# A two-layer sandwich on eight cores: projection slots that follow the arriving x, eight PSUM banks in the output projection, reordered stage borders, a last tile in quarters

## The chip, the cores and the metric

The kernel runs on the eight cores of one Trainium2 chip. Each core computes one of the eight batch entries (2048 rows of 2048 elements) and the cores exchange nothing. The time is device microseconds of the slowest core; lower is better.

## The reference, cut to what matters

```python
def _L0_attn_ref(x, W_q, W_kv, W_o):          # 16 heads of 128, per batch entry
    q = (x @ W_q.T).reshape(B, S, H, hd)
    kv = (x @ W_kv.T).reshape(B, S, H, hd)
    qf = _l2_normalize_complex(jnp.fft.fft(q, axis=-1))
    kvf = _l2_normalize_complex(jnp.fft.fft(kv, axis=-1))
    kvf = jnp.cumsum(kvf, axis=1)             # over the sequence
    values_hat = jnp.fft.ifft(qf * kvf, axis=-1).real
    return values_hat.reshape(B, S, D) @ W_o.T

def _L0_ffn_ref(x, W, b, lora_A, lora_B, gate_w, gate_b):
    base = x_flat @ W.T + b
    logits = x_flat @ gate_w.T + gate_b       # 8 experts, rank 16
    topk_logits, topk_idx = jax.lax.top_k(logits, 2)
    gates = jax.nn.softmax(topk_logits, axis=-1)
    ...                                       # the two chosen experts' A, B products, gated and summed
    return base + lora_update

x = x + _layernorm(_L0_attn_ref(_layernorm(x), W_q, W_kv, W_o))
x = x + _layernorm(_L0_ffn_ref(_layernorm(x), ...))   # x is [8, 2048, 2048] float32
```

## The kernel before

A core has three stages. Weights and x are float32 in memory and are cast to bf16 by the transfers that GpSimd issues (its queue is called POOL's in the profile); SyncE (SP) issues the others. Every engine executes its own list in the order in which the Python code appends to it (`Lane`), with waits on semaphores between the lists. Nothing is planned automatically: the order in the code is the order on the engine, for the DMA queues too.

**Stage 1, projection and mixing.** `slots` lists 64 slots (s, b): s is one of 16 sets of weights (even: W_kv of a pair of heads, odd: W_q of the same pair) and b one of four blocks of 512 sequence rows. For each set two strips of 128 rows (`raw_load`, four buffers RAW in turn) are loaded, `center` subtracts each row's mean (a sum on ScalarE, the shift on VectorE; it takes the place of the first layernorm's mean), and `fold_w` multiplies a strip by the Fourier matrix PHIT in four groups of four 128-column matmuls (PSUM banks 4 to 6 in turn; `fold_evac` copies a group out on ScalarE), so that the projection gives the spectrum at once. `project` then does a slot's 32 matmuls of 512 columns (2 parts r, 16 chunks c) into banks 0 and 1 for even slots, 2 and 3 for odd ones. Work on other things is mixed in after the n-th matmul (`fills`). x comes transposed, in four blocks of 4 MB (as float32), each in four transfers, in the order: strips of set 0, x block 0, strips of set 1, blocks 1 and 2, strips of set 2, block 3. Sets 0 and 1 are computed block by block as x comes; from slot 8 on each set runs over its four blocks.

After a slot: `evacuate` (ScalarE, PSUM to KT or QT), `square` (VectorE), `norm` (one TensorE matmul with BONES, after matmul 24 of the next slot), `invert` (ScalarE, logarithm and exponential), `normalize` (VectorE). When a set is complete, `long_piece` takes one queued piece per slot on VectorE: two scans (the cumulative sum, reads KT, writes KC) after an even set, two pairs of products (write VH) after an odd one; slot 8 takes two. `evacuate` waits until the scans have read KT. In slots with b of 2 or 3, `fold_o` folds W_o by the inverse transform and stores it; it is reloaded in four quarters (`wo_landed`, over XT's blocks) when the last slots have used x.

**Stage 2, output projection.** 16 tiles of 128 rows: `out_mm(t, nn, chunks)` does the 16 matmuls of a quarter nn. `early` are chunks 0 to 13, `late` 14 and 15 (the last pair of heads, ready last). `ybank` gives a tile's four quarters four of banks 0 to 5. `attn_norm` (layernorm and residual) and `next_norm` (the second layer's normalized input, transposed by a DMA into VH) run on VectorE; the bank is free after the multiply-add of `attn_norm`. One row strip of W per tile is loaded by `w_load`.

**Stage 3, second layer.** For each tile: `lora_head` (16 matmuls of 136 columns into bank 6, then the router's small operations on VectorE), `lora_turn` (a transpose in bank 7), four quarters of `ffn_mm` and `lora_mm`, then `ffn_half` (bias and statistics, two per tile) and `ffn_norm` on VectorE, and a 1 MB store from SP. The bias is loaded by SP behind the last transpose.

## Time and profile before

| what | value |
|---|---|
| time, median of 3 runs | 1047.61 us (1044.85 to 1070.08) |
| the profiled execution | 1045.74 us |
| its span on the slowest core (core 6) | 1044.0 us |
| spans of cores 0 to 7 | 1037.4, 1042.2, 1037.0, 1040.3, 1042.0, 1035.7, 1044.0, 1037.3 us |
| granted TensorE clock, all cores | 0.980 to 0.984 |
| busy: TensorE, VectorE, ScalarE, GpSimd | 95%, 56%, 33%, 5% |

The span runs from the first to the last instruction of a core; the device time is a little longer. Names of engines: PE is TensorE's matmuls, PEld its weight loads, DVE VectorE, ACT ScalarE, POOL GpSimd, SP SyncE. L358 is line 358 of the kernel. A clock of 1.00 is 2.4 GHz, 0.50 is 1.2 GHz.

### The profile page before, as it was taken

The page shows a single profiled execution, that of the slowest core. Times are in us where ns is not written, and L with a number is a line of the kernel's source. Part 1 is how long each engine was busy: PE and PEld are TensorE (multiplying, and loading weights), DVE is VectorE, ACT ScalarE, POOL GpSimd, SP SyncE. Part 2 cuts the span into 40 slices and gives each one's busy share as a digit, 9 for nine tenths or more (in the row PEclk, how much of TensorE's full clock was granted, in tenths as well). Part 3 has the DMA queues.
Part 4 walks back from the last instruction along what each step waited for, and adds up shares of the span by engine and source line. Part 5 has one row for each costly group of instructions (what it writes and reads, how often), then busy time and mean ns, then how long its engine had stood idle before and what let it go on. Part 6 is the DMA issues. An engine that isn't in the chain of part 4 may idle for free.

```text
span 1044.0 us, 13983 instructions; the slowest of 8 cores (1035.7 to 1044.0 us)
## 1 busy us (share of the span) xinstructions
PE 989.9 (95%) x5072; PEld 470.0 (45%) x5072; DVE 582.9 (56%) x834; ACT 344.9 (33%) x578; POOL 52.8 (5%) x102
## 2 busy tenths in 40 slices
PE   3899899999999999999988899999988999999995
PEld 1345344444444444444433344444434444444442
DVE  0124655455654456655465576666764557557555
ACT  3455566676667755555320000000000000000000
POOL 4000000000000000000001000000100000000000
PEclk9899999999999999999999999999998999999998
DMA  8994356555555322220286888788885132232221
GB/s 133 171 171 67 68 84 114 106 101 85 92 108 101 67 35 41 41 42 1 85 238 98 118 183 146 149 156 144 179 154 167 61 121 99 83 121 98 85 101 81
DMA packets 64659, 112.22 MB, mean 107 GB/s; under 512 B 37072, under 2 KB 45264, under 8 KB 61904
## 3 DMA queue, kind: packets, MB, share of 16 engines
q0 software_dynamic: 14112, 51.42, 32.8%
q1 hardware_dynamic: 50480, 59.91, 19.6%
q8 instruction: 41, 0.67, 0.2%
q14 instruction: 26, 0.21, 0.1%
HBM read 120.79 MB, written 33.55 MB: 148 GB/s over the span
## 4 chain that ended last, share of the span: by engine, by line
PE 88%; DMA 5%; DVE 3%; ACT 1%; DVEq 1%; issue 1%; POOL 0%; SPq 0%; ACTq 0%; POOLq 0%
PE PS L358 41%; PE PS L769 20%; PE PS L596 19%; PE PS L289 2%; DMA WK<-wq 2%; DMA VH<-WK 2%; PE PS L392 1%; PE PS L313 1%; PE PS L724 1%; PE PS L776 1%; DVEq L81 1%; DMA XT<-bias 1%; DVE WK L418 0%; DVE WK L630 0%; ACT WK L259 0%
## 5 line engine op out<-in xcount | busy, mean ns | idle before, releaser
L358 PE MATMUL PS<-XT,WK 128*128 128x512 bf16 x2048 | 487.6, 383 | 1.9 <-ACT WK L273 1.9
L358 PEld LDWEIGHTS PS<-XT,WK 128*128 128x128 bf16 x2048 | 197.0, 99 | 221.4 <-issue 10.1
L596 PE MATMUL PS<-XT,VH 128*128 128x512 bf16 x1024 | 224.9, 383 | 7.0 <-DVE WK L630 7.0
L769 PE MATMUL PS<-WK,VH 128*128 128x512 bf16 x896 | 207.8, 385 | 3.7 <-DVE WK L630 3.7
L596 PEld LDWEIGHTS PS<-XT,VH 128*128 128x128 bf16 x1024 | 100.9, 99 | 130.6 <-issue 12.6
L385 DVE TENSOR_TENSOR WK<-WK 128x1024 bf16<-128x1024 bf16 x64 | 44.3, 692 | 169.9 <-ACT WK L377 169.9
L769 PEld LDWEIGHTS PS<-WK,VH 128*128 128x128 bf16 x896 | 87.5, 99 | 106.7 <-issue 8.9
L608 ACT ACTIVATE SM<-SM 128x1 f32<-128x1 f32 x48 | 14.2, 295 | 275.9 <-DVE SM L620 113.2
L273 ACT ACTIVATE WK<-PS 128x512 bf16<-128x512 f32 x128 | 74.3, 593 | 56.5 <-PE PS L289 54.7
L785 DVE TENSOR_TENSOR XT<-PS,XT 128x1024 f32<-128x1024 f32 x32 | 39.2, 1225 | 71.3 <-PE PS L755 51.1
L377 ACT ACTIVATE WK<-PS 128x1024 bf16<-128x1024 f32 x64 | 65.6, 1024 | 18.9 <-DVE WK L418 7.4
L418 DVE TENSOR_TENSOR_SCAN WK<-WK,SM 128x2048 bf16<-128x2048 bf16 x16 | 70.7, 4423 | 1.3
L289 PE MATMUL PS<-PHIT,WK 128*128 128x128 bf16 x512 | 51.5, 230 | 19.4 <-DVE WK L263 15.3
L259 ACT ACTIVATE WK<-WK 128x2048 bf16<-128x2048 bf16 x32 | 60.9, 1903 | 20.0 <-DMA WK<-wq 11.0
L401 ACT ACTIVATE WK<-PS 128x512 f32<-128x512 f32 x64 | 38.2, 597 | 88.0 <-PE PS L392 86.9
L289 PEld LDWEIGHTS PS<-PHIT,WK 128*128 128x128 bf16 x512 | 40.7, 103 | 48.0 <-issue 21.8
L618 DVE BATCH_NORM_STATS2 SM<-PS 128x6 f32<-128x512 f32 x64 | 41.2, 688 | 34.3 <-PE PS L596 34.3
L261 DVE TENSOR_SCALAR SM<-SM 128x1 f32<-128x1 f32 x32 | 4.9, 154 | 90.1 <-ACT WK L259 89.1
L273 ACT ACTIVATE VH<-PS 128x512 bf16<-128x512 f32 x64 | 37.8, 591 | 33.4 <-PE PS L313 32.6
L411 DVE TENSOR_TENSOR WK<-WK 128x1024 bf16<-128x1024 bf16 x64 | 43.8, 685 | 1.6 <-ACT WK L404 1.6
L404 ACT ACTIVATE WK<-WK 128x512 bf16<-128x512 f32 x64 | 40.4, 631 | 9.4 <-issue 0.8
L791 DVE BATCH_NORM_STATS2 SM<-XT 128x6 f32<-128x512 f32 x64 | 41.2, 685 | 2.9
(65 smaller groups left out, 568.8 us busy)
## 6 DMA issues: line engine op xcount, KB each, us to landing
out<-XT SPq DMA_DIRECT2D x16, 1024.0 KB, 4.8
WK<-wkv POOLq DMA_DIRECT2D x16, 512.0 KB, 6.1
XT<-xt POOLq DMA_DIRECT2D x16, 512.0 KB, 39.1
WK<-wq POOLq DMA_DIRECT2D x16, 512.0 KB, 6.0
WK<-wot POOLq DMA_DIRECT2D x16, 512.0 KB, 6.5
wos<-VH SPq DMA_DIRECT2D x32, 256.0 KB, 6.9
XT<-wos SPq DMA_DIRECT2D x4, 2048.0 KB, 9.8
WK<-x POOLq DMA_DIRECT2D x16, 512.0 KB, 8.2
```

The costliest lines, as they stand in the source:

```text
L259: t_sum = act.mark(lambda e: e.activation(RAW[i], RAW[i], AF.Identity, accum_out=SUM[k]))
L273: tok = act.mark(lambda e: e.activation(dst, src, AF.Identity))
L289: return e.matmul(bank(b, k * 128, (k + 1) * 128), RAW[i][:, c * 128:(c + 1) * 128], PHIT[:, :], start=True, stop=True)
L358: return e.matmul(bank(bk + r), WF[s % 3][:, c * 256 + r * 128:c * 256 + (r + 1) * 128], XT[:, b * 8192 + c * 512:b * 8192 + (c + 1) * 512 ...
L377: evac_tok[i] = act.mark(lambda e: e.activation(dst, src, AF.Identity))
L385: dve.do(lambda e: e.tensor_mul(sq.rearrange("p (r t) -> p r t", r=2), src, src))
L411: inv_free[i % 2] = dve.mark(lambda e: e.tensor_mul(t, t, inv))
L418: tok = dve.mark(lambda e: e.tensor_tensor_scan(KC[:, r * 2048:(r + 1) * 2048], KT[:, r * 2048:(r + 1) * 2048], zb, 0.0, ALU.add, ALU.add))
L596: return e.matmul(bank(bk), VH[:, c * 2048 + t * 128:c * 2048 + (t + 1) * 128], XT[:, nn * 8192 + c * 512:nn * 8192 + (c + 1) * 512], star ...
L618: dve.do(lambda e, nn=nn: e.bn_stats(ST[:, 6 * nn:6 * nn + 6], bank(ybank(t, nn))))
L769: pe.do(lambda e, c=c: e.matmul(bank(bk), VH[:, c * 2048 + t * 128:c * 2048 + (t + 1) * 128], wchunk(c, nn * 512, (nn + 1) * 512), start=( ...
L791: dve.do(lambda e, k=k, ch=ch: e.bn_stats(ST[:, 6 * ch:6 * ch + 6], y[:, k * 512:(k + 1) * 512]))
```

## The change

- **Loads.** The four strips of sets 0 and 1 are loaded first, then x blocks 0 (in eight parts) and 1, then the strips of set 2 and blocks 2 and 3. The small constants except PHIT are issued by SP only when block 0 has landed.
- **Start.** Each strip's centring is put one strip ahead of its folds, and the folds' copies alternate between ScalarE and VectorE.
- **Slots 0 to 7.** The two slots of a block are computed together: `part(i, k)` does the chunks of part k of one slot, and the two slots take turns with the arriving parts. The folds of set 2 go between parts of blocks 2 and 3. norm(6) and the centring of set 3's first strip come behind block 3; the folds of set 3 in slot 8 start after matmul 14, every fifth.
- **KT2.** Set 2's spectrum goes to a buffer of its own (in VH, chunks 10 and 11). Slot 8 takes one long piece.
- **First border.** `ybank` uses all eight banks; the first group of tile 0 is put ahead of norm(63) and what follows it; the early groups are (0,0) to (0,3) and (1,0).
- **Second border.** Tile 0's first two early groups come ahead of its router head, router 1 comes behind all of tile 0, tile 1's first quarter ahead of tile 0's expert matmuls, and `ffn_half(0, 0)` behind those. `fbank` keeps the six banks of before.
- **Last tile.** Its second half is added and measured by quarters, ScalarE shifts three of the four quarters of the residual, and four stores of 256 KB take the place of one of 1 MB.

```diff
+    KT2 = VH[:, 10 * 2048:12 * 2048]
...
-    t_bones = l_const[1].start(sp, BONES[:, :], bones_d.ap())
-    t_sgn = l_const[2].start(sp, SGN, sgn_d.ap())
-    t_psi = l_const[3].start(sp, PSI[:, :], psi_d.ap())
-    t_ident = l_const[4].start(sp, IDENT[:, :], ident_d.ap())
-    t_gb = l_const[5].start(sp, GBB, gb_d.ap())
...
+    NPART = [8, 4, 4, 4]
+    l_xt = [[Landing(nc, "xt%d_%d" % (b, k)) for k in range(NPART[b])] for b in range(4)]
...
+    def fold_evac(b, t_mm, dst, src, lane):
+        lane.wait(t_mm)
+        if lane is act:
+            tok = act.mark(lambda e: e.activation(dst, src, AF.Identity))
+        else:
+            tok = dve.mark(lambda e: e.tensor_copy(dst, src))
         bank_free[b] = tok
...
+        lane.wait(wf_free[s % 3])
+        wf_ready[s].append(fold_evac(b, tok, dst, src, lane))
...
+    def project(i, order, fills):
+
 
         s, b = slots[i]
         bk = 2 * (i % 2)
-        order = [(r, c) for r in range(2) for c in range(NCH)]
-        if s < 2:
-            order = [(r, c) for c in range(NCH) for r in range(2)]
-        fills = list(fills)
+        fills = sorted(fills, key=lambda f: f[0])
         pe.wait(*wf_ready[s])
         pe.wait(bank_free[bk], bank_free[bk + 1])
-        tok = None
         for n, (r, c) in enumerate(order):
-            if s < 2 and c % 4 == 0:
-                pe.wait(xt_landed[b][c // 4])
+            if s < 2:
+                pe.wait(xt_landed[b][c * NPART[b] // NCH])
 
             def mm_r(e, c=c, bk=bk, r=r):
                 return e.matmul(bank(bk + r), WF[s % 3][:, c * 256 + r * 128:c * 256 + (r + 1) * 128],
                                 XT[:, b * 8192 + c * 512:b * 8192 + (c + 1) * 512],
                                 start=(c == 0), stop=(c == NCH - 1))
-            if n == 31:
-                tok = pe.mark(mm_r)
+            if (r, c) == (1, NCH - 1):
+                slot_done[i] = wf_free[s % 3] = block_last[b] = pe.mark(mm_r)
...
+    def spec(s):
+
+        if s == 2:
+            return KT2
+        return KT if s % 2 == 0 else QT
...
-        act.wait(slot_done[i], kt_free[0] if s % 2 == 0 else qt_free[0])
+        act.wait(slot_done[i])
+        if s != 2:
+            act.wait(kt_free[0] if s % 2 == 0 else qt_free[0])
...
-            KC[:, r * 2048:(r + 1) * 2048], KT[:, r * 2048:(r + 1) * 2048], zb, 0.0, ALU.add, ALU.add))
+            KC[:, r * 2048:(r + 1) * 2048], spec(2 * p)[:, r * 2048:(r + 1) * 2048], zb, 0.0, ALU.add, ALU.add))
...
-    raw_load(("w", 0, 0))
-    raw_load(("w", 0, 1))
-    xt_load(0)
-    raw_load(("w", 1, 0))
-    raw_load(("w", 1, 1))
-    xt_load(1)
-    xt_load(2)
-    for a in range(2):
-        center(("w", 0, a))
-    for a in range(2):
+    for job in raw_jobs[:4]:
+        raw_load(job)
+    for b in range(2):
+        xt_load(b)
+
+    first = raw_jobs[:4]
+    center(first[0])
+    for k, job in enumerate(first[:3]):
+        center(first[k + 1])
         for g in range(4):
-            fold_w(("w", 0, a), g)
+            fold_w(job, g, act if g % 2 == 0 else dve)
     raw_load(("w", 2, 0))
     raw_load(("w", 2, 1))
+    xt_load(2)
     xt_load(3)
-
+    sp.wait(xt_landed[0][-1])
+    t_bones = l_const[1].start(sp, BONES[:, :], bones_d.ap())
...
+    def part(i, k, fills=()):
+
+        b = slots[i][1]
+        n = NCH // NPART[b]
+        project(i, [(r, c) for c in range(k * n, (k + 1) * n) for r in range(2)], fills)
+
+
+    for b in range(4):
+        i0, i1 = 2 * b, 2 * b + 1
+        n = NPART[b]
+        strips = []
+        if b == 3:
+            strips = [(lambda g=g: fold_w(("w", 2, 1), g)) for g in range(4)]
+        if b >= 1:
+            evacuate(i0 - 1)
+            square(i0 - 1)
+        part(i0, 0)
+        if b == 0:
+            for g in range(4):
+                fold_w(first[3], g, act if g % 2 == 0 else dve)
+        if b >= 1:
+            norm(i0 - 2)
+            invert(i0 - 2)
+            normalize(i0 - 2)
+        for k in range(1, n):
+            part(i0, k)
+            if strips:
+                strips.pop(0)()
+            part(i1, k - 1)
+            if strips:
+                strips.pop(0)()
+            if b >= 1 and k == 1:
+                norm(i1 - 2)
+                invert(i1 - 2)
+                normalize(i1 - 2)
+            if b == 2 and k >= 2:
+                center(("w", 2, k - 2))
+        evacuate(i0)
+        square(i0)
+        if b == 2:
+            for g in range(2):
+                fold_w(("w", 2, 0), g)
+        part(i1, n - 1)
+        if b == 2:
+            for g in range(2, 4):
+                fold_w(("w", 2, 0), g)
+            raw_load(("w", 3, 0))
+        if b == 3:
+            raw_load(("w", 3, 1))
+            raw_load(("o", 0, 0))
+            raw_load(("o", 1, 0))
+            norm(i0)
+            invert(i0)
+            center(("w", 3, 0))
...
+            first = 14 if i == 8 else 4
+            step = 5 if i == 8 else 8
+            fills += [(first + step * g, lambda g=g: fold_w(fold, g)) for g in range(4)]
...
-        if i == 8:
-            long_piece()
-        if i == 0:
-            for a in range(2):
-                for g in range(4):
-                    fold_w(("w", 1, a), g)
-            raw_load(("o", 0, 0))
-            raw_load(("o", 1, 0))
...
-    norm(last)
-    invert(last)
-    normalize(last)
-    queue_pieces(last)
-    while pieces:
-        long_piece()
-    t_attn = vh_ready[15]
...
-        return 2 * ((2 * t + nn // 2) % 3) + nn % 2
+        return 4 * (t % 2) + nn
...
-    for t, nn in ((0, 0), (0, 1), (0, 2), (1, 0), (1, 1)):
+    out_mm(0, 0, early)
+    norm(last)
+    invert(last)
+    normalize(last)
+    queue_pieces(last)
+    while pieces:
+        long_piece()
+    for t, nn in ((0, 1), (0, 2), (0, 3), (1, 0)):
         out_mm(t, nn, early)
-    for nn in range(3):
+    pool.wait(vh_ready[15], slot_done[last], norm_tok[last % 2], inv_tok[last])
+    x_load(0)
+    x_load(1)
+    for nn in range(4):
         out_mm(0, nn, late)
-    out_mm(0, 3, every)
     attn_norm(0)
...
-            out_mm(1, 1, late)
+            out_mm(1, 1, every)
...
+    def fbank(t, nn):
+        return 2 * ((2 * t + nn // 2) % 3) + nn % 2
...
+    def last_tile_end(t):
+
+
+        y, x1 = Y[t % 3], X1R[t % 3]
+        for ch in (2, 3):
+            cs = slice(ch * 512, (ch + 1) * 512)
+            bk = fbank(t, ch)
+            dve.wait(f_tok[(t, ch)])
+            dve.do(lambda e, cs=cs, bk=bk: e.tensor_add(y[:, cs], bank(bk), BIAS[:, cs]))
+            dve.drain()
+            dve.do(lambda e, cs=cs, ch=ch: e.bn_stats(ST[:, 6 * ch:6 * ch + 6], y[:, cs]))
+        dve.drain()
+        t_rs = rstd(dve.mark(lambda e: e.bn_aggr(MV, ST)), MV[:, 1:2], LV, RS)
+        dve.wait(t_rs)
+        t_nmr = dve.mark(lambda e: e.scalar_tensor_tensor(NMR, MV[:, 0:1], -1.0, RS, ALU.mult, ALU.mult))
+        dve.drain()
+        dve.wait(x1r_landed[t])
+        act.wait(t_nmr, x1r_landed[t])
+        dve.do(lambda e: e.tensor_scalar(x1[:, 0:512], x1[:, 0:512], NMR, None, ALU.add))
+        dve.drain()
+        for ch in range(4):
+            cs = slice(ch * 512, (ch + 1) * 512)
+            if ch > 0:
+                dve.wait(act.mark(lambda e, cs=cs: e.activation(x1[:, cs], x1[:, cs], AF.Identity, bias=NMR)))
+            tok = dve.mark(lambda e, cs=cs: e.scalar_tensor_tensor(
+                y[:, cs], y[:, cs], RS, x1[:, cs], ALU.mult, ALU.add))
+            sp.wait(tok)
+            final.append(l_fin[ch].start(sp, out_d.ap()[t * 128:(t + 1) * 128, cs], y[:, cs]))
...
+    ffn_mm(0, 0, early)
+    ffn_mm(0, 1, early)
     lora_head(0)
-    for t in range(NT):
-        if t == 0:
-            for nn in range(2):
-                ffn_mm(0, nn, early)
-            lora_turn(0)
-            for nn in (2, 3):
-                ffn_mm(0, nn, early)
-                if nn == 2:
-                    for k in range(2):
-                        ffn_mm(0, k, late)
-                        lora_mm(0, k)
-                    ffn_half(0, 0)
-            lora_head(1)
-            for nn in (2, 3):
-                ffn_mm(0, nn, late)
-                lora_mm(0, nn)
-            ffn_half(0, 1)
-            lora_turn(1)
+    ffn_mm(0, 2, early)
+    ffn_mm(0, 3, early)
+    for nn in range(4):
+        ffn_mm(0, nn, late)
+    lora_head(1)
+    lora_turn(0)
+    ffn_mm(1, 0, every)
+    for nn in range(4):
+        lora_mm(0, nn)
+    ffn_half(0, 0)
+    ffn_half(0, 1)
+    ffn_norm(0)
+    x1r_load(3)
+    lora_turn(1)
+    for t in range(1, NT):
+        for nn in range(4):
+            if t == 1:
+                if nn == 0:
+                    ffn_mm(1, 1, every)
+                if nn > 1:
+                    ffn_mm(1, nn, every)
+            else:
+                ffn_mm(t, nn, every)
+            lora_mm(t, nn)
+            if nn == 1:
+                ffn_half(t, 0)
+                if t + 1 < NT:
+                    lora_head(t + 1)
+        if t + 1 < NT:
+            ffn_half(t, 1)
+            lora_turn(t + 1)
+            ffn_norm(t)
+            if t + 3 < NT:
+                x1r_load(t + 3)
         else:
-            for nn in range(4):
-                ffn_mm(t, nn, every)
-                lora_mm(t, nn)
-                if nn == 1:
-                    ffn_half(t, 0)
-                    if t + 1 < NT:
-                        lora_head(t + 1)
-            ffn_half(t, 1)
-            if t + 1 < NT:
-                lora_turn(t + 1)
-        ffn_norm(t)
-        if t + 3 < NT:
-            x1r_load(t + 3)
-    sp.wait(*out_stored)
+            last_tile_end(t)
+    sp.wait(*out_stored, *final)
```

## Rows read from the trace of the kernel before

**Rows 1.** The page's first part: busy us, share of the span, instructions.

```profile
PE 989.9 (95%) x5072; PEld 470.0 (45%) x5072; DVE 582.9 (56%) x834; ACT 344.9 (33%) x578; POOL 52.8 (5%) x102
```

**Rows 2.** The chain that ended last, at 46 us: start, us, what.

```profile
46.67 6.91 PE PS L358 x32
```

**Rows 3.** Windows, 35 to 40 us: busy per engine, granted clock, DMA share, GB/s.

```profile
35.00:40.00 5.00, 3.40 (x23) 2.18 (x24) 0.91 (x2) 4.88 (x9) 1.06 (x2) 0.50 1.02 168
```

**Rows 4.** Timeline, 0 to 48 us: start, us, engine, line, operation [idle before <-releaser].

```profile
20.23 9.92 PE L358 MATMUL PS<-XT,WK 128*128 128x512 bf16 x32 [0.99 <-ACT WK L273]
...
21.87 0.56 POOL L98 DMA_DIRECT2D XT<-xt  x1
...
32.96 1.91 ACT L259 ACTIVATE WK<-WK 128x2048 bf16<-128x2048 bf16 x1 [1.43 <-DMA WK<-wq]
...
39.19 7.26 PE L358 MATMUL PS<-XT,WK 128*128 128x512 bf16 x24 [0.89 <-ACT WK L273]
```

**Rows 5.** DMA issues at 22.0 us: count, KB each, us to landing.

```profile
XT<-xt POOLq DMA_DIRECT2D x1, 512.0 KB, 54.9
```

**Rows 6.** Timeline, 88 to 116 us: the slots after the first scans.

```profile
93.01 1.02 ACT L377 ACTIVATE WK<-PS 128x1024 bf16<-128x1024 f32 x1 [0.36 <-PE PS L358]
...
108.37 1.02 ACT L377 ACTIVATE WK<-PS 128x1024 bf16<-128x1024 f32 x1 [7.44 <-DVE WK L418]
...
110.90 0.38 PE L392 MATMUL PS<-WK,BONES 128*128 128x512 bf16 x1 [4.12 <-DVE WK L387]
...
114.99 1.02 ACT L377 ACTIVATE WK<-PS 128x1024 bf16<-128x1024 f32 x1 [1.11 <-PE PS L358]
```

**Rows 7.** DMA issues of the whole run: two of the small constants.

```profile
SM<-sgn SPq DMA_DIRECT2D x1, 0.5 KB, 8.0
SM<-gb SPq DMA_DIRECT2D x1, 4.0 KB, 17.1
```

**Rows 8.** Timeline, 530 to 600 us: the border to the output projection.

```profile
537.52 0.38 PE L392 MATMUL PS<-WK,BONES 128*128 128x512 bf16 x1 [2.74 <-DVE WK L387]
537.73 22.57 PE L596 MATMUL PS<-XT,VH 128*128 128x512 bf16 x96
...
563.93 27.79 PE L596 MATMUL PS<-XT,VH 128*128 128x512 bf16 x128 [3.63 <-DVE WK L630]
...
588.21 0.81 DVE L646 TENSOR_SCALAR WK<-WK,SM 128x2048 bf16<-128x2048 bf16 x1 [8.72 <-DMA VH<-WK]
...
595.11 30.12 PE L596 MATMUL PS<-XT,VH 128*128 128x512 bf16 x131 [3.40 <-DVE WK L630]
```

**Rows 9.** DMA issues, 530 to 536 us: the fourth quarter of W_o.

```profile
XT<-wos SPq DMA_DIRECT2D x1, 2048.0 KB, 10.6
```

**Rows 10.** Timeline, 769 to 801 us: the border to the second layer.

```profile
769.46 1.11 PE L724 MATMUL PS<-WK,VH 128*128 128x136 bf16 x16
...
774.26 7.53 PE L769 MATMUL PS<-WK,VH 128*128 128x512 bf16 x28 [3.68 <-DVE WK L630]
...
790.49 1.23 DVE L785 TENSOR_TENSOR XT<-PS,XT 128x1024 f32<-128x1024 f32 x1 [8.83 <-DMA XT<-bias]
...
793.01 0.15 DVE L731 TENSOR_TENSOR SM<-PS,SM 128x8 f32<-128x8 f32 x1
...
795.17 0.27 PE L755 MATMUL PS<-IDENT,WK 128*128 128x128 bf16 x1 [3.26 <-DVE WK L745]
795.23 5.98 PE L769 MATMUL PS<-WK,VH 128*128 128x512 bf16 x14
```

**Rows 11.** Timeline, 1030 us to the end: VectorE after the last matmul.

```profile
1032.48 1.22 DVE L785 TENSOR_TENSOR XT<-PS,XT 128x1024 f32<-128x1024 f32 x1 [4.67 <-PE PS L776]
...
1035.15 0.27 DVE L796 BATCH_NORM_AGGREGATE SM<-SM 128x2 f32<-128x24 f32 x1
...
1037.33 2.35 DVE L804 SCALAR_TENSOR_TENSOR XT<-XT,SM 128x2048 f32<-128x2048 f32 x1
```

**Rows 12.** DMA issues, 1039 us to the end: the last store.

```profile
out<-XT SPq DMA_DIRECT2D x1, 1024.0 KB, 3.8
```

More of the change, by code:

```diff
@@ L481, in build_nc @@
+    whole = [(r, c) for r in range(2) for c in range(NCH)]
     for i, (s, b) in enumerate(slots):
+        if s < 2:
+            continue
         fold = cent = out_head = None
-        if s < 2:
-            if i in (5, 6):
-                fold = ("w", 2, i - 5)
-            if i in (4, 5):
-                cent = ("w", 2, i - 4)
-            if i == 7:
-                cent = ("w", 3, 0)
-        else:
-            if b < 2 and s + 1 < NSET:
-                fold = ("w", s + 1, b)
-            if b == 0 and s + 1 < NSET:
-                cent = ("w", s + 1, 1)
-            if b == 3 and s + 2 < NSET:
-                cent = ("w", s + 2, 0)
-            if b >= 2 and s <= 9:
-                out_head = 2 * (s - 2) + b - 2
+        if b < 2 and s + 1 < NSET:
+            fold = ("w", s + 1, b)
+        if b == 0 and s + 1 < NSET:
+            cent = ("w", s + 1, 1)
+        if b == 3 and s + 2 < NSET:
+            cent = ("w", s + 2, 0)
+        if b >= 2 and s <= 9:
+            out_head = 2 * (s - 2) + b - 2
@@ L502, in build_nc @@
         fills = []
         if fold is not None:
-            fills += [(4 + 8 * g, lambda g=g: fold_w(fold, g)) for g in range(4)]
+            first = 14 if i == 8 else 4
+            step = 5 if i == 8 else 8
+            fills += [(first + step * g, lambda g=g: fold_w(fold, g)) for g in range(4)]
         if out_head is not None:
@@ L508, in build_nc @@
             fills.append((16, lambda: center(cent)))
-        if i >= 1:
-            evacuate(i - 1)
-            square(i - 1)
-            fills.append((24, lambda: (norm(i - 1), invert(i - 1))))
-        if i >= 2:
-            normalize(i - 2)
-            queue_pieces(i - 2)
-        if i == 0:
-            for a in range(2):
-                center(("w", 1, a))
-        project(i, sorted(fills, key=lambda f: f[0]))
-        long_piece()
-        if i == 8:
-            long_piece()
-        if i == 0:
-            for a in range(2):
-                for g in range(4):
-                    fold_w(("w", 1, a), g)
-            raw_load(("o", 0, 0))
-            raw_load(("o", 1, 0))
+        evacuate(i - 1)
+        square(i - 1)
+        fills.append((24, lambda: (norm(i - 1), invert(i - 1))))
+        normalize(i - 2)
+        queue_pieces(i - 2)
+        project(i, whole, fills)
+        long_piece()
         if fold is not None and fold[1] + 1 < NSET:
@@ L780, in ffn_half @@
     def ffn_half(t, half):
-        b0 = ybank(t, 2 * half)
+        b0 = fbank(t, 2 * half)
         y = Y[t % 3][:, half * 1024:(half + 1) * 1024]
@@ new lines, in build_nc @@
+    final = []
+    l_fin = [Landing(nc, "fin%d" % i) for i in range(4)]
+    ffn_mm(0, 0, early)
+    ffn_mm(0, 1, early)
+    lora_head(0)
+    ffn_mm(0, 2, early)
[32 more added lines that the diff above has]
+                x1r_load(t + 3)
+        else:
+            last_tile_end(t)
```

38 lines of the change are left out of this document (15 added, 23 removed).

## The prediction

> **What bounds the kernel now.** I read the page's first part, then the chain of waits, then the timeline wherever TensorE stood still. TensorE is busy 95% of the span [rows 1], and in the long middle it runs with no hole: one slot of the projection is 32 matmuls in 6.91 us, 0.216 us each [rows 2]. No other engine and no transfer sets the time there, so the change can win only where TensorE stands or runs at its lower clock. Those places are four: the start, the slot after the first scans, the two stage borders, and the tail behind the last matmul. A matmul of 512 columns takes 0.216 us at 2.4 GHz and 0.427 at 1.2 GHz (the second price is read at the second border, below), so after each hole the second price has to be looked for too. The granted clock at 35 to 40 us is 0.50 [rows 3]; the engine had idled through most of the nine microseconds before 39.
>
> **Start.** Before, the queue carries in steps of 512 KB: two weight strips, x block 0 (four), two strips, block 1, block 2, two strips, block 3, 22 steps. The eighth step lands where its centring begins, at 32.96, the 22nd at 21.87 + 54.9 = 76.8 [rows 4, 5]: 3.13 us a step, so the fourth landed at 20.4. TensorE does 32 matmuls of slot 0 from 20.23 and then has nothing until the strips of steps 7 and 8 are centred and folded; slot 1 starts at 39.19 [rows 4].
> After, all four strips are steps 1 to 4, block 0 is steps 5 to 8 (in eighths: 22.0 to 33.0), block 1 9 to 12, then two strips, block 2 15 to 18, block 3 19 to 22. From the landing of the last strip to the first matmul of its set took 39.19 - 32.96 = 6.2 us; the same chain from 20.4 gives 26.6. Four matmuls have then been done, 252 of slots 0 to 7 are left; before, 224 were left at 39.19. Slot 7 ended at 92.8 (its evacuation starts at 93.01 [rows 6]), so after it ends at 26.6 + 53.6 + 28 x 0.216 + 0.4 (bank 0 is evacuated for 1 us while only four matmuls run) = 86.7. The other work in these slots (norms, folds of set 2) is the same.
> Does x keep up? A block is 64 matmuls, 13.8 us and some 1.1 of norms and folds, and comes in 12.5. TensorE reaches the parts of block 1 from 41 on (36.1 to 45.5 landed), of block 2 at 56, 58, 61.5, 65 (54.9, 58.0, 61.1, 64.3) and of block 3 from 71 (67.4 and later). No wait, but in block 2 a margin of half a microsecond or less; a step that is late by 2 us costs up to 2. Half of the folds' evacuations go to VectorE, which is idle there; I price this at zero (bounds -1 to +1).
> The BONES constants were loaded first and now leave on SP when block 0 has landed, at 33; norm(0) is in TensorE's order at about 42. Beside a full x stream the small loads took 8.0 us (sgn) and 17.1 (gb, with three small loads ahead of it) [rows 7]. BONES is first in its queue now, so 8 is the nearer price: 41, just in time. Taken at 0, at worst 8 us.
> Slots 7 and 8 are new in order: norm(6) comes right behind slot 7's last eight matmuls, 1.7 us after slot 6 ended, and the chain evacuate, square, sum needs 2.74 (the hole before norm(63) [rows 8]): 1.0 us. Behind it on ScalarE stand invert(6), then centring of w(3,0) (1.91 each [rows 4]), then evacuate(7); the first fold of set 3 in slot 8 waits for that centring: its end is some 1.7 us after TensorE comes there (bounds 0 and 3).
> Slot 9 gains: evacuation of slot 8 waited 7.44 us for the scans that read KT, and norm(8) let TensorE stand 4.12 us, then slow [rows 6]. With KT2 that write waits for nothing; one scan only runs per slot, and square(8) is ready well before matmul 24. After: 86.7 + 1.0 + 1.7 + 64 matmuls 13.8 + eight folds and three norms 2.4 = 105.6 for the end of slot 9, which before was 114.8. **Gain 9.2 us.** Later slots have the pattern they had.
>
> **Border to the output projection.** Slot 63 ends at 537.52 - 2.74 = 534.8 (call it E), and the projection's last matmul at 769.5. In between are the 2.74 us before norm(63), 3.63 and 3.40 before two tiles whose banks the VectorE frees late, and slow matmuls: 96 in 22.57 (20.7 at full speed), 131 in 30.12 (28.3), but 128 in 27.79, none lost [rows 8]. After, 14 matmuls (3.0 us) stand ahead of norm(63), which hides its 2.74; eight banks put tile 2's first bank 128 matmuls behind the start, 27.6 us, when tile 0 was complete at 18 and needs 4.5 to release it (before: complete after 92 of the 96 matmuls, 559.4; released at 563.93). What is late next is the weight quarter 3: it is loaded when slot 63 is done and took 10.6 us [rows 9]. The fourth group, moved ahead, reaches it at E + 9.3 rather than E + 16: it stands 1.4 us. The transpose of tile 0 held VectorE until 588.21, 28.8 us after tile 0's last matmul, and the release of a bank followed 6.9 later. After: E + 18.4 + 28.8 + 6.9 = E + 54.1, tile 4 wants it at E + 56.9. No wait. Sum: 1024 x 0.216 + 0.2 + 1.4 = 222.7 against 234.7. **Gain 12.0 us**; without the 1.4, 13.4; with slow clock behind it, 10.
>
> **Border to the second layer.** Holes of 3.68 and 3.26 us, 28 matmuls in 7.53 (6.05) and 14 in 5.98 (0.427 each, for 3.02) [rows 10]: 11.4 us in all. After, tile 0 starts in banks 0 and 1, free since tile 14; the router head wants bank 6, released as before 5.6 us after the last matmul, and comes at 6.05. Weights 14 and 15, loaded at the projection's end, are wanted at 13 us, before at about 16 without a wait; taken at 0 (at most 3). But the bias holds VectorE until 790.49, 21.0 us after the projection's end [rows 10], and that is unchanged: it leaves SP behind the last transpose. From there VectorE has two halves of tile 0, its norm, the first half of tile 1 and router 2: 2.67, 2.67, 4.53, 2.67 [rows 11] and 2.16 (793.01 to 795.17 [rows 10]) = 14.7, ready at 35.7. TensorE wants router 2's turn after 14 + 14 + head + 28 + 8 + head + 16 + 4 + 18 + head + 34 matmuls, 136 x 0.216 + 3 x 1.11 = 32.7. A new hole of 3.0 us, and behind it a slow stretch: after the old holes of 3.3 to 3.7 us that cost 0, 1.8, 1.5 and 3.0, mean 1.6. **Gain 11.4 - 4.6 = 6.8 us.** Before, tile 0 was spread so that VectorE got router 1 in time; the reorder moves the stall one tile on and does not remove all of it.
>
> **Last tile.** From the last matmul to the end: 1032.48 to 1039.68 on VectorE, then 3.8 us of a 1 MB store [rows 11, 12]. By quarters the add and the shift are half and a quarter as long (-0.6, -0.5), the final multiply-add is as long in sum (ScalarE's shifts of later quarters run beside it), and the last store is 256 KB. Its landing is between 3.8 and, by bytes alone, 1.0; I take 2.2. **Gain 2.7 us** (1 to 4).
>
> **Sum.** 9.2 + 12.0 + 6.8 + 2.7 = 30.7. Span 1044.0 - 30.7 = 1013.3, and 1.7 lie around it in the profiled execution (1045.74): 1015. That execution is 1.9 below the median shown, 0.9 above the fastest. This is the slowest core; the others (1035.7 to 1042.2, the table) do the same matmuls and so must have had less of these holes. They gain less and end at about the same place, so the slowest should stay near 1015.
>
> **Rivals.** (a) No new hole at the second border: the bias is there earlier by 3 us on some cores, or the hole leaves the clock alone: 1010 to 1012. For: cores with a span of 1036 had less at this border or the first. (b) The start wins less: x late by a step, or BONES late by up to 8. In block 2 the margin is half a microsecond. With 5 to 8 us lost: 1020 to 1023. (c) The first border keeps a stall, quarter 3 later than 10.6 or the first transpose longer than 18: 3 us and 2 of clock: 1020. (d) The change does not do what it says at the start: the turns of parts bring nothing and slots 0 to 7 end at 92.8 after all: 1015 + 6 = 1021, and with 6 us more lost at BONES or at a border within 2%. (e) **Slower than before**: TensorE now takes x in parts with a wait at each, its clock falls at some and rises late. At 1.2 GHz a matmul costs 0.211 more; of 252, 147 slow ones eat the 31 us, and all of them slow give 1015 + 53 = 1068. The rows speak against it: slot 0 of the old kernel also took parts, of 3.13 us, and came out of the slow level within its 32 matmuls (9.92 us where 6.91 is full speed: some 14 slow [rows 2, 4]). The new parts arrive faster than they are used, so after 27 us there is no wait to fall in.
> The Trainium skill, TensorE: Matmul & The Clock Gate, section HAM oscillation, says that a loop whose matmul groups each wait for a DMA falls back to half clock in each of them. By that rule the whole start would be slow and (e) would happen; in this trace the slow stretches stand behind the holes named above, and in the start no such hole is expected after 27 us.
>
> **Chances.** The forecast, 1012 to 1019: 0.50. (a) and a little less 0.15, (b) 0.14, (c) 0.10, (d) 0.08, (e) 0.03. The range takes in (a) to (c): 1004 to 1026. A difference of 2% (21 us, 1026.7) is about what a measurement of this kernel can tell from none. Faster 0.92, same 0.05, slower 0.03.
>
> **What would show it.** TensorE dense from about 27 us; slot 8 near 88, a hole of 1 to 2 us in it; no hole at slot 9; about 1.4 us of wait for the weights of group (0,3); no wait for banks in the projection; a hole of 3 us at the third router turn with VectorE's multiply as its releaser; four stores at the end. Wrong if TensorE waits for x in block 2, for BONES at 42, or if the clock row shows 0.5 between 30 and 90 us.

## The result, and the profile after

The changed kernel takes 1017.93 us (median of six runs, lowest 1017.02). Against the kernel before, run beside it, the ratio is **0.974, interval 0.971 to 0.977**, which on some 1045 us is 27 us. A second measurement later gave 0.975 (0.973 to 0.977). Ratios leave out executions in which one die ran at a lower clock, the medians given do not. The forecast was 1015 us and 30.7 us less. The profiled execution took 1017.06 us, its slowest core is core 6 again, with a span of 1015.1 (the eight: 1008.6 to 1015.1).

What TensorE waited for on that core (time in all, times, longest), against the holes of before in [rows 6, 8, 10]:

```profile
PE PS L291 <- DVE WK L262: 13.5, 2, 11.9
PE PS L826 <- ACT WK L805: 4.2, 1, 4.2
PE PS L357 <- DMA XT<-xt: 3.2, 2, 2.0
PE PS L291 <- ACT WK L273: 2.9, 3, 1.4
PE PS L634 <- DMA XT<-wos: 1.3, 1, 1.3
```

Of the first row, 11.9 us are the start itself, before anything has been folded, and 1.6 are the first fold of set 3 in slot 8. The bank waits (`DVE WK L630` before) are gone, so is the router's (`DVE WK L745`). New are a wait for ScalarE, waits for x, and one for the output weights. The span divides at two marks, the end of slot 63 and the last matmul of the output projection:

| core 6, us | before | after | gain | forecast |
|---|---|---|---|---|
| to the end of slot 63 | 534.8 | 525.2 | 9.6 | 9.2 |
| output projection | 234.7 | 222.7 | 12.0 | 12.0 |
| second layer, to the start of its last matmul | 262.5 | 257.8 | 4.7 | 6.8 |
| from there to the end | 12.0 | 9.5 | 2.5 | 2.7 |

**The start**, timeline of after from 25 to 106 us, answering to [rows 4, 6]:

```profile
25.48 15.69 PE L357 MATMUL PS<-XT,WK 128*128 128x512 bf16 x68
...
41.02 0.38 PE L396 MATMUL PS<-WK,BONES 128*128 128x512 bf16 x1
...
55.68 1.89 PE L357 MATMUL PS<-XT,WK 128*128 128x512 bf16 x8 [1.99 <-DMA XT<-xt]
...
59.00 1.24 PE L357 MATMUL PS<-XT,WK 128*128 128x512 bf16 x5 [1.22 <-DMA XT<-xt]
...
92.30 0.38 PE L291 MATMUL PS<-PHIT,WK 128*128 128x128 bf16 x4 [1.56 <-DVE WK L262]
...
97.88 1.02 ACT L381 ACTIVATE VH<-PS 128x1024 bf16<-128x1024 f32 x1
...
105.57 1.02 ACT L381 ACTIVATE VH<-PS 128x1024 bf16<-128x1024 f32 x1
```

The dense run begins at 25.48 and not 39.19. The 68 matmuls take 15.69 us where 14.7 is full speed: about five were slow, then the clock was up. TensorE stands for x twice, in block 2; each of the eight cores stands for x there, for 1.5 to 3.2 us in all. The evacuations of slots 8 and 9 write VH (that is KT2) and wait for no scan; slot 9 ends at 105.4, before at 114.8.

**The first border**, timeline from 525 us, answering to [rows 8]:

```profile
525.17 3.19 PE L634 MATMUL PS<-XT,VH 128*128 128x512 bf16 x14
...
528.20 0.38 PE L396 MATMUL PS<-WK,BONES 128*128 128x512 bf16 x1
528.41 6.21 PE L634 MATMUL PS<-XT,VH 128*128 128x512 bf16 x28
...
535.88 79.37 PE L634 MATMUL PS<-XT,VH 128*128 128x512 bf16 x367 [1.26 <-DMA XT<-wos]
```

norm(63) stands for nothing. The one hole is where the fourth group reaches weight quarter 3; behind it no wait follows in the whole projection (the row ends with the view, at 615 us; its 367 matmuls take 0.216 us each).

**The second border**, timeline from 747 us, answering to [rows 10], and the window behind its hole with the granted clock as the third number from the end, answering to [rows 3]:

```profile
767.90 0.22 PE L802 MATMUL PS<-IDENT,WK 128*128 128x128 bf16 x1
...
768.87 1.22 DVE L835 TENSOR_TENSOR XT<-PS,XT 128x1024 f32<-128x1024 f32 x1 [3.03 <-DMA XT<-bias]
...
774.39 0.26 DVE L846 BATCH_NORM_AGGREGATE SM<-SM 128x2 f32<-128x24 f32 x1 [0.43 <-issue]
774.75 0.29 ACT L646 ACTIVATE SM<-SM 128x1 f32<-128x1 f32 x1 [9.75 <-DVE SM L846]
775.24 0.20 ACT L648 ACTIVATE SM<-SM 128x1 f32<-128x1 f32 x1 [0.19 <-issue]
775.35 0.26 ACT L805 ACTIVATE WK<-PS 128x128 bf16<-128x128 bf16 x1
...
775.75 1.01 PE L826 MATMUL PS<-WK 128*128 128x512 bf16 x2 [4.18 <-ACT WK L805]
...
778.37 4.76 PE L819 MATMUL PS<-WK,VH 128*128 128x512 bf16 x14
```

```profile
775.00:784.00 9.00, 8.25 (x37) 4.35 (x38) 6.83 (x13) 0.72 (x4) 0.00 (x0) 0.64 0.47 151
```

Read ScalarE's rows L646 and L805 together. L805 is the copy of router 1's transposed weights, which TensorE's L826 needs. TensorE had made them at 768 (L802), 7 us earlier, but ScalarE executes in the order of the code, and ahead of L805 stands L646, the logarithm of tile 0's norm, idle for 9.75 us until VectorE has tile 0's statistics. TensorE stands 4.18 us; over the 9 us from 775 the mean granted clock is 0.64.

The other cores show how much of this the late bias adds. On four of them (1, 3, 4, 7) VectorE's first addition for tile 0 waits for its matmuls and not for the bias, and TensorE still stands 3.1 us at the same place. Core 6 is the core with the latest bias: its addition starts 1.1 us later than the matmuls allow, and the hole is 1.1 us longer.

**The tail**, timeline and DMA issues, answering to [rows 11, 12]:

```profile
1006.12 0.69 DVE L866 TENSOR_TENSOR XT<-PS,XT 128x512 f32<-128x512 f32 x1 [2.21 <-PE PS L826]
...
1009.80 2.74 DVE L882 SCALAR_TENSOR_TENSOR XT<-XT,SM 128x512 f32<-128x512 f32 x4
```

```profile
out<-XT SPq DMA_DIRECT2D x4, 256.0 KB, 2.3
```

### The profile page after: what moved, and what is told of

Same layout as the page of the kernel before. It is cut to its first block, busy times and chain, and to the rows that moved or that the text cites. A ratio compares the mean times of both kernels' runs of the same rounds, so it can differ in the third digit from the quotient of the medians.

```text
span 1015.1 us, 14019 instructions; the slowest of 8 cores (1008.6 to 1015.1 us)
## 1 busy us (share of the span) xinstructions
PE 979.7 (97%) x5072; PEld 468.3 (46%) x5072; DVE 588.5 (58%) x846; ACT 342.4 (34%) x573; POOL 54.8 (5%) x106
## 4 chain that ended last, share of the span: by engine, by line
PE 89%; DMA 6%; DVE 2%; issue 1%; ACT 1%; DVEq 1%; SPq 0%; POOL 0%; ACTq 0%; POOLq 0%
PE PS L357 40%; PE PS L634 21%; PE PS L819 20%; DMA XT<-xt 4%; PE PS L291 3%; PE PS L771 1%; PE PS L315 1%; PE PS L826 1%; PE PS L396 1%; DMA XT<-wos 1%; DMA XT<-bias 1%; DMA WK<-wkv 1%; ACT WK L258 0%; DVEq L81 0%; SPq L695 0%
## 5 line engine op out<-in xcount | busy, mean ns | idle before, releaser
L357 PE MATMUL PS<-XT,WK 128*128 128x512 bf16 x2048 | 482.6, 380 | 3.2 <-DMA XT<-xt 3.2
L634 PE MATMUL PS<-XT,VH 128*128 128x512 bf16 x1024 | 221.5, 379 | 1.3 <-DMA XT<-wos 1.3
L819 PE MATMUL PS<-WK,VH 128*128 128x512 bf16 x896 | 205.1, 381 | 0.0
L634 PEld LDWEIGHTS PS<-XT,VH 128*128 128x128 bf16 x1024 | 100.1, 98 | 122.3 <-issue 1.7
L389 DVE TENSOR_TENSOR WK<-WK 128x1024 bf16<-128x1024 bf16 x60 | 41.5, 692 | 151.6 <-ACT WK L381 147.6
L646 ACT ACTIVATE SM<-SM 128x1 f32<-128x1 f32 x48 | 14.2, 295 | 270.0 <-DVE SM L682 108.0
L273 ACT ACTIVATE WK<-PS 128x512 bf16<-128x512 f32 x120 | 70.4, 592 | 61.8 <-PE PS L291 60.4
L381 ACT ACTIVATE WK<-PS 128x1024 bf16<-128x1024 f32 x60 | 61.4, 1024 | 29.1 <-PE PS L357 25.7
L422 DVE TENSOR_TENSOR_SCAN WK<-WK,SM 128x2048 bf16<-128x2048 bf16 x14 | 62.0, 4425 | 1.2
L415 DVE TENSOR_TENSOR WK<-WK 128x1024 bf16<-128x1024 bf16 x60 | 41.1, 686 | 17.2 <-ACT WK L408 17.2
L273 ACT ACTIVATE VH<-PS 128x512 bf16<-128x512 f32 x64 | 37.8, 591 | 33.1 <-PE PS L315 32.3
L408 ACT ACTIVATE WK<-WK 128x512 bf16<-128x512 f32 x64 | 40.4, 631 | 8.9 <-DVE VH L449 0.4
## 6 DMA issues: line engine op xcount, KB each, us to landing
out<-XT SPq DMA_DIRECT2D x15, 1024.0 KB, 4.8
```

Of the source, the lines that this page charges most:

```text
L273: tok = act.mark(lambda e: e.activation(dst, src, AF.Identity))
L357: return e.matmul(bank(bk + r), WF[s % 3][:, c * 256 + r * 128:c * 256 + (r + 1) * 128], XT[:, b * 8192 + c * 512:b * 8192 + (c + 1) * 512 ...
L381: evac_tok[i] = act.mark(lambda e: e.activation(dst, src, AF.Identity))
L389: dve.do(lambda e: e.tensor_mul(sq.rearrange("p (r t) -> p r t", r=2), src, src))
L408: inv_tok[i] = act.mark(lambda e: e.activation(INV[i % 2], LNT[i % 2], AF.Exp, scale=-0.5))
L415: inv_free[i % 2] = dve.mark(lambda e: e.tensor_mul(t, t, inv))
```

## The experiments

The open questions were the second border, where the gain was smallest against the forecast, and whether each part earned what the marks give it. All are edits of the changed kernel. Differences are between ratios to the kernel before (changed kernel 0.974), 0.001 being about 1 us. The interval is about plus or minus 1.7 us for an edit and 2 to 3 us for the changed kernel, so by time alone a difference below 3 us is no more than a hint; there the trace has to decide.

### The turn first: whose queue is it?

```diff
-    ffn_norm(0)
-    x1r_load(3)
     lora_turn(1)
+    ffn_norm(0)
+    x1r_load(3)
```

> The changed kernel with lora_turn(1) put ahead of ffn_norm(0), so that ScalarE's copy for router 1 stands ahead of tile 0's logarithm and exponential. Theory Q (the hole of 4.18 us before the expert matmuls of tile 1 is ScalarE's order: the copy stands behind a logarithm that waits for tile 0's statistics): that hole is gone. What is late next is VectorE's router 2, so a hole of about 3.5 us opens at the third router turn; the time falls by 0 to 2 us, to about 1017. Theory P (the prediction's: the bias and VectorE's backlog make the hole, wherever it is): the hole before the expert matmuls stays at about 4 us and the time does not move.

Measured: 1015.88 us, ratio 0.9725 (0.9711 to 0.974). Timeline of this kernel from 772 us:

```profile
772.48 0.59 PE L826 MATMUL PS<-WK 128*128 128x512 bf16 x2
...
784.38 0.35 DVE L792 SCALAR_TENSOR_TENSOR WK<-PS,SM 128x128 bf16<-128x128 f32 x1
...
784.88 0.26 PE L802 MATMUL PS<-IDENT,WK 128*128 128x128 bf16 x1 [3.52 <-DVE WK L792]
```

The wait for ScalarE is gone. Between the two places `lora_turn(1)` passes only work of VectorE, ScalarE and the queues, and it has none on VectorE itself, so what changed is ScalarE's order. In its place is the hole that the prediction had named: the third router turn, released by VectorE's multiply, 3.52 us, with slow matmuls behind it. The time is lower by 1.6 us, no more than a hint. Two limits lay one behind the other, ScalarE's order first.

### Tile 0's norm behind router 2

```diff
-    ffn_norm(0)
-    x1r_load(3)
     lora_turn(1)
...
                     lora_head(t + 1)
+                if t == 1:
+                    ffn_norm(0)
+                    x1r_load(3)
```

with tile 0's statistics in ST3, which is free in this stage.

> As the run with the turn first, and tile 0's norm goes behind router 2 on VectorE (its statistics in a place of their own). Theory Q with VectorE's order as second cause: no hole of more than 0.5 us in the second layer, TensorE never leaves 2.4 GHz there, and the time falls by the hole and the slow matmuls behind it, 4.2 + 3.2 = 7.4 us, to about 1010.5. Theory P (the late bias sets it): a hole of 1 to 4 us stays somewhere at the border, time 1013 to 1017.

Measured: 1012.25 us, ratio 0.9688 (0.9672 to 0.9704), 5.5 us below the changed kernel. The second layer to its last matmul takes 250.7 us (core 3, the slowest) where the changed kernel took 257.8. Window of the slowest core: TensorE busy through all 40 us, at a granted clock of 1.00:

```profile
760.00:800.00 40.00, 40.00 (x225) 19.79 (x224) 25.67 (x53) 3.25 (x13) 0.00 (x0) 1.00 0.48 159
```

So the border's remaining 7.1 us go with the order of two in-order queues. On core 3 the bias did not hold VectorE in this execution; on cores 4 and 6 it did (waits of 3.1 and 2.1 us), and TensorE did not stand there either. With the new order a bias late by this much cost nothing; with the old one it lengthened the hole.

This run also shows how small the margin of the eight banks is: on core 3 TensorE stands 2.03 us for a bank in the projection (`PE PS L634 <- DVE WK L668`), which no core of the changed kernel's first profile does.

### The bias early

```diff
         if t == 15:
             t_bbt = l_bbt.start(pool, BBT, bbt_d.ap())
+            l_bias = Landing(nc, "bias")
+            sp.wait(y_tok[(15, 0)])
+            t_bias = l_bias.start(sp, BIAS, bias_d.ap())
...
-    l_bias = Landing(nc, "bias")
...
-    t_bias = l_bias.start(sp, BIAS, bias_d.ap())
```

> The changed kernel with the bias loaded as soon as quarter 0 of the last tile is done, ahead of the last transpose. Theory P: VectorE starts on tile 0 about 1.3 us earlier (then its matmuls are the last thing it waits for) and the hole before the expert matmuls shrinks from 4.2 to about 2.9; if the bias were the whole cause it would be gone, 1010. Theory Q: shrinks by those 1.3 us only and stays behind ScalarE's logarithm; time lower by 1 to 2 us, about 1016.

Measured: 1017.5 us, ratio 0.9743 (0.9727 to 0.9759): no change clear of noise. What TensorE waited for on its slowest core:

```profile
PE PS L827 <- ACT WK L806: 3.1, 1, 3.1
...
PE PS L820 <- DMA XT<-wt: 1.5, 1, 1.5
```

The hole before the expert matmuls shrank by 1.1 us (1.3 forecast), which is VectorE's earlier start, and the slow matmuls behind it by as much again; 1.5 us are lost: the bias now travels beside weights 14 and 15, and TensorE stands for these. What stays, 3.1 us, is the hole of the cores on which the bias was never late. The bias lengthened the hole and did not make it.

### x block 2 ahead of set 2's strips

```diff
+    xt_load(2)
     raw_load(("w", 2, 0))
     raw_load(("w", 2, 1))
-    xt_load(2)
     xt_load(3)
```

> The changed kernel with x block 2 queued ahead of set 2's strips. If the 3.2 us that TensorE waits in block 2 are the place in the queue, they are gone (block 2 lands 6 us earlier, the strips at 60 to 64 us, wanted at 68): start shorter by 2.5 to 3.2 us, time about 1014.5. Rival: the wait moves to block 3 or to the strips' folds, or a BONES wait takes its place, and the time stays at 1017 to 1018.

Measured: ratio 0.9717 (0.9697 to 0.9736, from two executions), 2.5 us below the changed kernel; the profiled execution took 1014.1 us. By time alone this is a hint. Its waits on the slowest core (core 1):

```profile
PE PS L396 <- DMA BONES<-bones: 1.3, 1, 1.3
...
PE PS L357 <- DMA XT<-xt: 0.3, 1, 0.3
```

The waits for x fall from 3.2 to 0.3. Slot 63 ends at 523.6 on this core, 1.6 earlier than on core 6 of the changed kernel; here BONES takes 1.3 of what was won.

### Six banks again

```diff
     def ybank(t, nn):
-        return 4 * (t % 2) + nn
+        return 2 * ((2 * t + nn // 2) % 3) + nn % 2
...
-    for t, nn in ((0, 1), (0, 2), (0, 3), (1, 0)):
+    for t, nn in ((0, 1), (0, 2), (1, 0), (1, 1)):
...
```

> The changed kernel with the six banks and the early groups of before in the output projection; norm(63) stays behind the first group. If the bank order is what the 12 us of the first border and part of the second were: a hole of 3.6 us returns before tile 1's third group, one of 3.7 us before tile 0 of the second layer, each with up to 2 us of slow matmuls, and the 1.3 us wait for the weights' quarter 3 goes. Time higher by 7 to 12 us, 1025 to 1030. Rival (the order of the groups and norm(63) did it, banks are free in time anyway): higher by less than 3 us.

Measured: 1031.32 us, ratio 0.9849 (0.983 to 0.9868), 11 us above the changed kernel. Waits of its slowest core:

```profile
PE PS L634 <- DVE WK L668: 6.5, 2, 3.6
PE PS L820 <- DVE WK L668: 4.8, 1, 4.8
...
PE PS L827 <- ACT WK L806: 3.1, 1, 3.1
```

The bank waits are back, in the projection (two) and before the second layer. Two things are read from the marks of this run. The projection takes 230.9 us (before 234.7, changed 222.7): of the 12 us, 3.8 come with norm(63)'s new place and 8.2 with the eight banks and the early groups that they allow, which this run took back together. And the second layer, from the projection's last matmul (757.3) to its own (1019.9), takes 262.6, before 262.5: the reorder of the second border without the two extra banks is worth nothing here. The bank wait is even longer, 4.8 us for 3.68 before, because the router head that stood ahead of it has moved behind. What the changed kernel gained there needs banks 0 and 1 to be free, and the new hole has to be taken off it.

### Without KT2

```diff
     def spec(s):
-        if s == 2:
-            return KT2
         return KT if s % 2 == 0 else QT
...
         long_piece()
+        if i == 8:
+            long_piece()
```

> The changed kernel without KT2: set 2 writes KT again, and slot 8 takes both scans. If KT2 is what removed the hole at slot 9: a hole of 4 to 6 us before norm(8) or the evacuation, with about 2 us of slow matmuls, time higher by 6 to 8 us, about 1024. Rival (the earlier start had moved the scans out of the way): no hole, the same time within 1 us.

Measured: 1026.61 us, ratio 0.9804 (0.9787 to 0.9821), 6.5 us above. Timeline, slots 8 and 9:

```profile
106.42 1.02 ACT L379 ACTIVATE WK<-PS 128x1024 bf16<-128x1024 f32 x1 [7.12 <-DVE WK L420]
...
108.95 0.58 PE L394 MATMUL PS<-WK,BONES 128*128 128x512 bf16 x1 [4.33 <-DVE WK L389]
```

The same pair of waits as before, 7.12 and 4.33 for 7.44 and 4.12 [rows 6].

### Set 1's strips behind x block 0

```diff
-    for job in raw_jobs[:4]:
+    for job in raw_jobs[:2]:
         raw_load(job)
-    for b in range(2):
-        xt_load(b)
+    xt_load(0)
+    for job in raw_jobs[2:4]:
+        raw_load(job)
+    xt_load(1)
```

> The changed kernel with the strips of set 1 queued behind x block 0, as before. The dense run of matmuls then starts 6.2 us after step 8 of the queue lands, near 39 us and not 25.5; the waits for x in block 2 (3.2 us) go. Time higher by about 10.5 us, 1028. Rival (the place in the queue matters little, since the two slots of a block overlap with the arrival either way): higher by 0 to 4 us.

Measured: 1027.0 us, ratio 0.981 (0.9793 to 0.9827), 7 us above. The dense run in its timeline:

```profile
38.73 15.13 PE L357 MATMUL PS<-XT,WK 128*128 128x512 bf16 x67
```

It begins 13.3 us later than in the changed kernel, and no wait for x follows: 3.2 us of the 13.3 come back there, and 0.6 because fewer matmuls are slow. Slot 63 ends at 534.3, 9.2 us later, and the span on core 6 is 8.9 us longer (1024.0 for 1015.1). The ratio says 7 with an uncertainty of about 3, which does not contradict this. The expected 10.5 us were a little too many.

Slot 7 ends at 96.5 in this run and at 92.8 in the kernel before. With the strips of set 1 late, taking turns loses, since four matmuls can run ahead of them where the kernel before ran the 32 of slot 0. The new order of slots 0 to 7 pays only together with the early strips. What the turns and the eight parts of block 0 give by themselves, with the strips early, no run separates.

### The last tile whole

```diff
         else:
-            last_tile_end(t)
+            ffn_half(t, 1)
+            ffn_norm(t)
```

> The changed kernel with the last tile's end as before: one addition of a half, one norm, one store of 1 MB. The prediction's 2.7 us for the quarters: time higher by 2.5 to 3, about 1020.5, and from the last matmul to the end 11.6 us and not 9. Rival (the store's landing is no shorter for a quarter than for the whole, only the 1.1 us on VectorE count): higher by 1 us.

Measured beside the changed kernel on one chip: 1020.67 against 1018.74 us, ratios 0.9778 (0.9762 to 0.9793) and 0.9747, so 2 to 3 us. From the start of the last matmul to the end its span has 12.5 us (11.6 expected), the changed kernel's 9.5. The store of 1 MB landed in 4.0 us after issue, the quarters in 2.3 each (the DMA rows):

```profile
out<-XT SPq DMA_DIRECT2D x1, 1024.0 KB, 4.0
```

### Folds copied by ScalarE alone

```diff
-            fold_w(job, g, act if g % 2 == 0 else dve)
+            fold_w(job, g)
...
-                fold_w(first[3], g, act if g % 2 == 0 else dve)
+                fold_w(first[3], g)
```

> The changed kernel with the first four strips' folds copied out by ScalarE alone. The prediction priced the split at nothing (bounds -1 to +1): the last strip's arrival and centring set the start, so the dense run begins at 25.5 to 26.5 us and the time is the same within 1 us, the more so as the wait for x in block 2 takes up what is won before it. Rival (ScalarE's queue of four copies and two sums per strip sets the start): the dense run begins 2 us or more later and the time is higher by 1 to 2 us.

Measured: 1016.06 us, ratio 0.9732 (0.9714 to 0.9749), beside 0.9747 for the changed kernel: no difference clear of noise. Timeline:

```profile
26.32 15.76 PE L357 MATMUL PS<-XT,WK 128*128 128x512 bf16 x67
...
56.53 1.67 PE L357 MATMUL PS<-XT,WK 128*128 128x512 bf16 x6 [1.93 <-DMA XT<-xt]
```

The run starts 0.8 us later and meets the same wait for x in block 2, on core 0 here and core 6 above. Across cores the end of slot 63 does not follow the start of the dense run: 24.65 us gives 526.7 (core 4, the changed kernel's second profile), 26.92 gives 525.2 (core 3 of this run). What the split wins, the arrival of x takes.

### The changed kernel beside them

> The changed kernel itself, as the measure for the two beside it and for the runs before: 1017 to 1019, ratio 0.974.

Measured: 1018.74 us, ratio 0.9747 (0.9727 to 0.9768). On its slowest core (core 4, 1017.9) the hole before the expert matmuls was 5.7 us:

```profile
771.82 1.23 DVE L835 TENSOR_TENSOR XT<-PS,XT 128x1024 f32<-128x1024 f32 x1 [4.59 <-DMA XT<-bias]
...
778.71 1.01 PE L826 MATMUL PS<-WK 128*128 128x512 bf16 x2 [5.73 <-ACT WK L805]
```

The bias held VectorE 2.6 us longer here than its matmuls did. The four cores on which it did not have a hole of 3.1 us each, as in the first profile; the other four have 3.8, 4.0, 4.7 and 5.7.

### Four edits together

The norm behind router 2, x block 2 first, BONES loaded at the start, and the centring of w(3,0) ahead of slot 6's evacuation:

```diff
     t_phit = l_const[0].start(sp, PHIT[:, :], phit_d.ap())
+    t_bones = l_const[1].start(sp, BONES[:, :], bones_d.ap())
...
-    t_bones = l_const[1].start(sp, BONES[:, :], bones_d.ap())
...
+        if b == 3:
+            center(("w", 3, 0))
         evacuate(i0)
...
             invert(i0)
-            center(("w", 3, 0))
```

> The changed kernel with four edits: tile 0's norm behind router 2 (measured alone: about 5 us lower), x block 2 ahead of set 2's strips (alone: about 2.5), BONES loaded first as before (up to 1.7 on some cores), and the centring of set 3's first strip ahead of slot 6's evacuation (the 1.6 us at slot 8's first fold). If the four holes are independent the gains add: 5 + 2.5 + 1 + 1.5 = 10 us lower, about 1007.5. Rival (they cover one another, a later wait takes what an earlier one gives): 1010 to 1012.

Measured: 1009.7 us median, ratio 0.9637 (0.962 to 0.9654): about 11 us below the changed kernel, 38 below the one before, the fastest of all. Waits of its slowest core (of the first row, 12.4 us are the start):

```profile
PE PS L292 <- DVE WK L263: 14.2, 2, 12.4
...
PE PS L635 <- DMA XT<-wos: 1.5, 1, 1.5
...
PE PS L358 <- DMA XT<-xt: 0.9, 1, 0.9
```

The gains add, as far as this measurement can tell: 10 us were expected of the sum. Two of the four, BONES and the centring, were not run alone. The hole at slot 8's first fold is gone. The largest left behind the start is new, 1.8 us at 67.03: set 2's strips now stand behind x block 2 in the queue, and their folds wait for them. On five of the cores the bias still held VectorE at the second border (2.7 to 3.7 us), and none of the eight has a hole there.

## Why the prediction was right or wrong

**The start** (forecast 9.2, measured 9.6). By its steps: dense from 26.6 (25.5), norm(0) at 42 with BONES at 41 (41.0, landed 32.30 + 8.1 = 40.4, no wait on this core, 0.4 to 1.5 on four others), the first fold of set 3 late by 1.7 (1.56), slot 9's end 105.6 (105.4). One step of it failed, "Does x keep up?", which said no wait. There were 3.2 us, on this core, and some on every core; by the prediction's own list of signs this was one of being wrong. TensorE came to block 2 at 53.7 and not at 56, and its first two parts landed at 55.7 and 59.0 and not at 54.9 and 58.0. So most of the wait is TensorE's own lead, and what moves slot 7's end is the second part, 1.0 us late: 87.3 for 86.7, with 0.4 us forecast for an evacuation that cost nothing. norm(6) at 87.33 stood for nothing where 1.0 us was forecast: that was a misreading of the order, in which slot 6 ends sixteen matmuls ahead of slot 7's end and not eight. These errors cancel, and that is luck; that the earlier start of the run brought nothing is not, since x sets the pace there. With x block 2 first the waits shrink to 0.3.

**The first border** (12.0, measured 12.0). The wait of 1.4 us for weight quarter 3 is there, 1.26; no wait for banks followed. That holds on all eight cores of the first profile; the margin is small, since single cores of later runs waited up to 2.0 us for a bank. The six-bank run splits the sum into 3.8 and 8.2.

**The second border is the step that was mis-sized**: 6.8 forecast, 4.7 measured, because a hole of 3.0 and 1.6 us of slow matmuls was forecast, 4.6 in all, and 4.18 and 2.9 came, 7.1 in all (from 775.75 to 783.61 is 7.9 us for 5.0 us of matmuls at full speed). The size is off because the queue was not the one named. The prediction walked VectorE's and TensorE's lists and put the hole at the third router turn. It did not walk ScalarE's, where the reorder moved `lora_turn(1)` behind `ffn_norm(0)`; in the kernel before it stood ahead. That wait comes ahead of tile 1's first expert matmuls and not at the third router turn, and is longer. The walk along VectorE was right: router 2 was to be ready 35.7 us after the projection's end, and was ready 35.6 after it (783.50). Removing ScalarE's wait alone uncovers the forecast hole at its forecast place, 3.52 us for 3.0. The bias, held to be the reason for VectorE's lateness, is only a part of it: it makes the hole longer by what it comes too late, 1.1 us on this core and 2.6 on the slowest of the second profile, over the 3.1 us that stand on every core without it.

**The last tile** (2.7, measured 2.5 in the span and 2 to 3 by time): landing of a quarter 2.3 us, taken as 2.2. From its first addition to its last multiply-add VectorE takes 0.8 us less, where 1.1 was forecast.

**The sum.** 30.7 forecast, 28.9 on the profiled core, 27 by the ratio. The first 2 us are the second border. The other 2 lie in the choice of the pair: the slowest core of the changed kernel's profiled execution took 1015.1, that of the others behind the ratio 1015.1 to 1018.8. Side by side on one chip the slowest cores have 1041.2 to 1043.4 before and 1015.5 to 1017.9 after, 26 us apart. A part of that spread is the second border again, whose hole was 3.1 to 4.2 us on the cores of the first profile and 3.1 to 5.7 on those of the second.

**The rivals.** (e) A slow clock through the whole start did not occur: on core 6, between and behind the two waits for x, 1.99 and 1.22 us, the granted clock stayed at 1.00 (window of after, 55 to 63 us, first row). In small it did occur on core 0, which stood for x once, for 3.07 us, and had a granted clock of 0.50 behind it (second row, 55 to 59 us). The prediction had set this aside with "there is no wait to fall in"; there was one. Eight matmuls took 3.57 us there and the next sixteen 4.69, for 1.89 and 3.61 on core 6.

```profile
55.00:63.00 8.00, 6.10 (x28) 2.69 (x29) 1.80 (x3) 1.30 (x3) 0.00 (x0) 1.00 1.04 168
...
55.00:59.00 4.00, 3.43 (x9) 1.23 (x10) 0.00 (x0) 0.00 (x0) 0.00 (x0) 0.50 1.02 172
```

The Trainium skill (TensorE: Matmul & The Clock Gate, HAM oscillation) describes a loop in which each group of matmuls waits for a DMA and starts at half clock again; the waits of its example are long ones. The trace agrees for the longer waits only: core 0's 3.07 us and the hole of 4.18 us at the second border had slow matmuls behind them, core 6's two short ones had none.

(d) A start that gains nothing is excluded by the 9.6 us of the table; the run with the strips in their old place shows that they hang on the strips. (b) That x or BONES would take part of it was right by kind, 3.2 and up to 1.5 us, and smaller than priced.

## What to carry to other kernels

When a block of code is moved, walk every engine's list past it, also that of the engine that only makes small copies: a copy of 0.26 us stood 7 us behind a logarithm that waited for statistics. Two limits can lie one behind the other, so that curing the first was worth under 2 us and curing both over 5. A late load can lengthen a hole that something else makes: compare the cores on which it was late with those on which it was not. An order that pays with its data early can lose without it: the turns of slots 0 to 7 lost 3.7 us at slot 7's end once the strips were late. A stream that is used at the speed at which it arrives takes back what is won ahead of it; then the order in the queue, and not the engine's work, is what to change.
